# A gated state-space mixer with a ternary FFN: the product of a unit's own tokens accumulates in PSUM one step later, B's weights are split, and GpSimd waits for VectorE's product

## The edit

- `from_own(c)` runs one step later, between the two halves of the projection of x, and accumulates into the bank of the product with the previous tokens (`p_y`), after VectorE has scaled that bank and added `d_x` to it in place. `y_own`'s own bank is gone; the freed bank (`p_t_prev`) takes the transposes of the previous tokens, which had shared `p_t` with the others.
- The gate's SiLU goes to the tile y in SBUF instead of back to its bank; `gated` is one multiplication.
- B's weights are split in `b_hi` and a low part like the others (except in the first group), so that B is projected by three fp32r matmuls instead of one in fp32. C stays.
- VectorE does half of the exponents of a group (all of group 1), which ScalarE did.
- The FFN begins a step later (`FFN_FROM = 2`); the scale of the up projection is a column factor where the hidden values are split, instead of a row that VectorE multiplies in.
- GpSimd waits in each step, with `decayed`, until VectorE's product of decay and gram for unit b is done.
- SyncE issues all weights of a step ahead of the row loads.
- The last units use other banks and tiles, and the order of the tail is new.

```diff
         pbc = ps("p_bc")
-        pt = ps("p_t")
+        pt, pv = ps("p_t"), ps("p_t_prev")
         pg = ps("p_g")
-        pyo, pyp = ps("p_y_own"), ps("p_y_prev")
+        py = ps("p_y")
         po = ps("p_o")
         esuf = pg[:, 0:NH]
-        row_banks = (po, pyo, pyp, pt)
...
+        def split_width(n):
+
+            return IW if ITEMS[n][0] in ("x", "g", "o") else KH * P
+
+        def hi_of(n):
+            return whi[PLACE[n] % NSPLIT] if in_ring(n) else bhi
+
...
+        def turned(tokens):
+
+            return pv if tokens is prev else pt
+
+        def y_turned(u):
+
+            return pg if u == UNITS - 2 else pt
+
+        def x_own(u):
+
+            return raw(AT["x", u, 0])[:, 0:UW] if u == UNITS - 1 else xso[:, :]
+
+        def y_bank(u):
+
+            return px[1] if u == UNITS - 1 else py
+
+        def gate_bank(u):
+
+            return px[0] if u == UNITS - 1 else pg
+
+        last_y_turned = (pt, pv, pg, py)
+        last_out = (px[0][:, 0:HID // 2], pbc[:, 0:HID // 2])
...
                             weights(n)
+                    for n in ahead:
+                        weights(n)
                     if s % 2 == 0:
-                        for n in ahead[0:6]:
-                            weights(n)
-                        if 2 <= s - FFN_FROM + 1 < FPROJ:
-                            ffn_scale(s - FFN_FROM + 1)
-                    else:
-                        for n in ahead[0:6]:
-                            weights(n)
-                        if 2 <= s - FFN_FROM + 1 < FPROJ:
-                            ffn_scale(s - FFN_FROM + 1)
-                        if 2 <= (s + 1) // 2 < G:
-                            decay_rows((s + 1) // 2)
-                        for n in ahead[6:]:
-                            weights(n)
+                        if 2 <= (s - FFN_FROM + 2) // 2 < FPROJ // 2:
+                            gate_scale((s - FFN_FROM + 2) // 2)
+                    elif 2 <= (s + 1) // 2 < G:
...
+                def decayed(u):
+
+                    pool.wait_ge(m_done, u + 1)
 
...
                 for s in range(2, UNITS - 1):
-                    c = s - 2
+                    b, c = s - 1, s - 2
                     ahead = step_items(s + 1)
                     if s % 2 == 0:
+                        low(ahead[0])
+                        decayed(b)
+                        for n in ahead[1:6]:
+                            low(n)
                         ffn_loads(s)
-                        for n in ahead[0:6]:
-                            low(n)
                     else:
                         for n in ahead[0:2]:
                             low(n)
+                        decayed(b)
                         y_rstd(c // 2)
-                        for n in ahead[2:5]:
+                        ffn_loads(s)
...
                 def gate(u):
 
                     act.wait_ge(g_mm, 2 * (u + 1))
-                    act.activation(pg[:, :], pg[:, :], ACT.Silu).then_inc(gate_silu, 1)
+                    after(act, yt_mm, u - 1)
+                    act.activation(y[u % 2][:, :], gate_bank(u)[:, :], ACT.Silu).then_inc(gate_silu, 1)
 
...
-                def decays(g):
-                    act.wait_ge(under, 2 + g)
-                    act.activation(lm[g % 2][:, :, :], lm[g % 2][:, :, :], ACT.Exp, scale=-1.0).then_inc(decay, 1)
-
-                def first_decays(half):
-
-                    if half:
-                        act.wait_ge(under_dve, 2)
+                def decays(g, half):
+
+                    if exponents_by_vector(g, half):
+                        act.wait_ge(under_dve, 2 + g)
                     else:
-                        act.wait_ge(under, 2)
-                    part = lm[0][:, half * HPU:(half + 1) * HPU, :]
-                    act.activation(part, part, ACT.Exp, scale=1.0 if half else -1.0).then_inc(decay, 1)
+                        act.wait_ge(under, 1 + max(g, 1))
...
+                def exponents(g):
+
+                    dve.wait_ge(cum_in[g % 2], 16 * ((g + 1) // 2))
+                    for h in range(0 if exponents_by_vector(g, 0) else HPU, HPG):
+                        at = g * HPG + h
+                        last = dve.tensor_scalar(lm[g % 2][:, h, :], lm[g % 2][:, h, :], cum[:, at:at + 1], 0.0,
+                                                 ALU.subtract, ALU.min)
+                    last.then_inc(under_dve, 1)
...
-                def add_own(u):
-
+                    dve.tensor_tensor(by_head(y_bank(u)[:, :]), by_head(y_bank(u)[:, :]), heads(ecum, u),
+                                      ALU.mult).then_inc(y_scaled, 1)
+
+                def add_skip(u):
+
+                    dve.wait_ge(y_scaled, u + 1)
+                    dve.wait_ge(dx_done, u + 1)
+                    dve.tensor_tensor(y_bank(u)[:, :], y_bank(u)[:, :], dx[:, :], ALU.add).then_inc(y_skip, 1)
+
+                def gated(u):
                     dve.wait_ge(yo_mm, u + 1)
-                    dve.wait_ge(dx_done, u + 1)
-                    after(dve, yt_mm, u - 1)
-                    after(dve, sq_done, u - 1)
-                    dve.tensor_tensor(y[u % 2][:, :], pyo[:, :], dx[:, :], ALU.add).then_inc(y_sum, 1)
-
-                def add_prev(u):
-
-                    dst = y[u % 2][:, :]
-                    dve.wait_ge(y_scaled, u + 1)
-                    dve.wait_ge(y_sum, u + 1)
-                    dve.tensor_tensor(dst, pyp[:, :], dst, ALU.add).then_inc(y_whole, 1)
-
-                def gated(u):
-                    dst = y[u % 2][:, :]
-                    dve.wait_ge(y_whole, u + 1)
                     dve.wait_ge(gate_silu, u + 1)
-                    dve.tensor_tensor(dst, pg[:, :], dst, ALU.mult).then_inc(y_done, 1)
+                    dve.tensor_tensor(y[u % 2][:, :], y_bank(u)[:, :], y[u % 2][:, :], ALU.mult).then_inc(y_done, 1)
...
-                for s in range(2, UNITS - 1):
+                conv(BLOCKS)
+                gated(0)
+                conv(block_of(2, 0))
+                y_low(0)
+                x_dt_prev(1)
+                x_dt_own(1)
+                skip(1)
+                exponents(1)
+                decayed_gram(1)
+                for s in range(3, UNITS):
                     a, b, c = s, s - 1, s - 2
                     if s % 2 == 0:
                         scale_prev(c)
-                        add_own(c)
-                        add_prev(c)
+                        add_skip(c)
+                        exponents(a // 2)
+                        conv(BLOCKS * (a // 2))
                         gated(c)
+                        conv(block_of(a, 0))
+                        y_low(c)
+                        conv(block_of(a, 1))
+                        x_dt_prev(b)
+                        x_dt_own(b)
+                        skip(b)
                         decayed_gram(b)
-                        y_low(c)
-                        conv(BLOCKS * (a // 2))
-                        x_dt_prev(b)
-                        conv(block_of(a, 0))
-                        x_dt_own(b)
-                        conv(block_of(a, 1))
-                        skip(b)
-                        ffn(s - FFN_FROM)
                     else:
                         scale_prev(c)
-                        add_own(c)
-                        add_prev(c)
+                        add_skip(c)
+                        if s == 3:
+                            conv(block_of(2, 1))
+                        ffn(s - 1 - FFN_FROM)
                         gated(c)
                         conv(block_of(a, 0))
                         grams(b // 2)
                         y_low(c)
+                        conv(block_of(a, 1))
                         y_variance(c // 2)
                         x_dt_prev(b)
+                        x_dt_own(b)
+                        skip(b)
+                        ffn(s - FFN_FROM)
                         decayed_gram(b)
-                        ffn(s - FFN_FROM)
-                        x_dt_own(b)
-                        conv(block_of(a, 1))
-                        skip(b)
-                        add_group(c // 2)
+                        if s < UNITS - 1:
+                            add_group(c // 2)
 
...
                     after(pe, gram_done, g)
+                    if g > 0:
+                        wait_hi(pe, at)
+                        wait_lo(pe, at)
                     for t in range(2):
                         n = CHALO if t else T
                         for k in range(KH):
                             ks = slice((t * KH + k) * P, (t * KH + k + 1) * P)
-                            last = pe.matmul(pbc[:, t * T:t * T + n], raw(at)[:, ks], xf[:, k, T - n:T],
-                                             start=k == 0, stop=k == KH - 1)
+                            if g > 0 and t == 0:
+                                lo = lo_ring[at % NRING]
+                                for m, (w, a) in enumerate(((bhi, xh), (bhi, xl), (lo, xh))):
```

(168 more changed lines are left out.)

304 lines of the change are left out of this document (144 added, 160 removed).

## The computation

```python
zxbcdt = hidden_states @ in_proj_w.T          # 512 -> gate 8192, x 8192, B and C 1024 each, dt 128
xBC = jax.nn.silu(conv(xBC) + conv_b)         # causal, 4 taps, per channel
dt = jax.nn.softplus(dt + dt_bias); Adt = -jnp.exp(A_log) * dt
Gm = jnp.einsum('bcihn,bcjhn->bhcij', C, B)
Y_diag = jnp.einsum('bhcij,bcjhd->bcihd', Gm * L, xs)     # L = exp of sums of Adt, xs = x * dt
...
y = (Y_diag + Y_off).reshape(b, l + pad, NH, HD) + D_res  # Y_off: from the states, D_res = D * x
y = y * jax.nn.silu(gate)
yg = y.reshape(b, l, G, GROUP_SIZE)
var = jnp.mean(yg * yg, axis=-1, keepdims=True)
y = (yg * jax.lax.rsqrt(var + EPS)).reshape(b, l, DIN) * norm_w
return y @ out_proj_w.T
...
hidden = jax.nn.silu(x_flat @ gate_w.T) * (x_flat @ up_w.T)   # the FFN, 512 -> 1792 -> 512,
out_flat = hidden @ down_w.T                                  # weights of -1, 0, 1 with a scale for each row
```

## The kernel as it stood

| | before |
|---|---|
| median of 3 runs | 319.96 us (319.78 to 320.98) |
| profiled execution, span of the slowest core | 321.4 us |
| other cores in it | 314.8 to 318.0 us |
| TensorE matmul busy | 297.9 us (93%) |
| VectorE busy | 254.9 us (79%) |
| ScalarE busy | 262.0 us (82%) |
| GpSimd busy | 244.5 us (76%), idle before `w_lo` 59.9 us, nearly all for ScalarE's `w_hi` |
| DMA | 76.89 MB, mean 239 GB/s |

### Its profile

How to read it: one execution, slowest core, us unless ns; L and a number is a source line. 1 busy time by engine, 2 the same in 40 slices (tenths; PEclk the granted TensorE clock), 3 DMA queues, 4 the chain that set the end, 5 groups by cost and what they waited for, 6 DMA issues and landing times.

```text
span 321.4 us, 7676 instructions; the slowest of 8 cores (314.8 to 321.4 us)
## 1 busy us (share of the span) xinstructions
PE 297.9 (93%) x2256; PEld 259.3 (81%) x2256; DVE 254.9 (79%) x528; ACT 262.0 (82%) x490; POOL 244.5 (76%) x131
## 2 busy tenths in 40 slices
PE   5798898999999699999999989998999989997994
PEld 5698687887989589898898969887897969886683
DVE  3677995989769589997978885787978785779985
ACT  2588289999696979897989799897989899899361
POOL 3574276986969489793999849993999849997750
PEclk9999999999999989999999999999999999999999
DMA  6999989999999999939987897839863796400001
GB/s 172 318 340 354 235 224 334 240 315 312 301 330 321 248 309 318 317 133 293 364 311 284 257 300 240 294 120 301 327 199 133 232 348 229 164 13 0 3 0 35
DMA packets 20200, 76.89 MB, mean 239 GB/s; under 512 B 2240, under 2 KB 3904, under 8 KB 18880
## 3 DMA queue, kind: packets, MB, share of 16 engines
q1 hardware_dynamic: 18288, 65.32, 64.4%
q0 software_dynamic: 1728, 11.01, 10.5%
q10 hardware_dynamic: 144, 0.07, 0.1%
HBM read 76.06 MB, written 0.33 MB: 238 GB/s over the span
## 4 chain that ended last, share of the span: by engine, by line
PE 53%; DMA 20%; ACT 12%; issue 6%; DVE 5%; SPq 3%; ACTq 0%; DVEq 0%
PE p_x L1120 17%; DMA w_raw<-in_w_items 12%; PE p_o L1152 9%; DMA decay<-cum_rows_dram 6%; PE p_bc L1103 5%; PE p_g L1138 5%; PE p_y_own L1233 4%; PE p_y_prev L1222 3%; PE p_t L1191 3%; PE p_bc L1251 2%; ACT w_hi L496 2%; DMA cum_rows_dram<-cum_rows 2%; ACT L517 2%; SPq L327 2%; ACT y_hi L525 2%
## 5 line engine op out<-in xcount | busy, mean ns | idle before, releaser
L394 POOL TENSOR_TENSOR w_lo<-w_raw,w_hi 128x1024 fp32r<-128x1024 f32 (+1 forms) x95 | 228.1, 2425 | 59.9 <-ACT w_hi L496 59.5
L496 ACT ACTIVATE w_hi<-w_raw 128x1024 fp32r<-128x1024 f32 (+1 forms) x95 | 96.6, 1053 | 13.5 <-DMA w_raw<-in_w_items 9.0
L763 DVE SCALAR_TENSOR_TENSOR x_conv<-p_x,param_cols,x_conv 128x255 f32<-128x255 f32 (+2 forms) x192 | 77.5, 471 | 9.2 <-ACT x_conv L508 9.0
L1120 PE MATMUL p_x<-xn_hi,w_hi 128*128 128x256 f32 x256 | 73.9, 289 | 0.9 <-DVE x_conv L763 0.9
L1120 PE MATMUL p_x<-xn_hi,w_lo 128*128 128x256 f32 x256 | 72.4, 283 | 0.0
L1120 PE MATMUL p_x<-xn_lo,w_hi 128*128 128x256 f32 x256 | 72.4, 283 | 0.0
L1120 PEld LDWEIGHTS p_x<-xn_hi,w_hi 128*128 128x128 f32 x256 | 49.0, 191 | 1.8 <-issue 1.1
L1120 PEld LDWEIGHTS p_x<-xn_lo,w_hi 128*128 128x128 f32 x256 | 49.0, 191 | 0.3
L1120 PEld LDWEIGHTS p_x<-xn_hi,w_lo 128*128 128x128 f32 x256 | 49.0, 191 | 0.0
L508 ACT ACTIVATE x_conv<-p_x,param_cols 128x256 f32<-128x256 f32 x64 | 32.6, 565 | 9.5 <-PE p_x L1120 7.9
L778 DVE TENSOR_TENSOR decay<-decay,gram_own 128x1024 f32<-128x1024 f32 x16 | 37.3, 2331 | 0.1
(11 more groups left out here) (170 smaller groups left out, 570.6 us busy)
## 6 DMA issues: line engine op xcount, KB each, us to landing
w_raw<-in_w_items SPq DMA_DIRECT2D x104, 512.0 KB, 12.3
decay<-cum_rows_dram SPq DMA_DIRECT2D x7, 1024.0 KB, 8.4
ffn_w<-in_gate_t POOLq DMA_DIRECT2D x4, 896.0 KB, 10.1
ffn_w<-in_up_t POOLq DMA_DIRECT2D x4, 896.0 KB, 11.4
ffn_w<-in_down_t POOLq DMA_DIRECT2D x3, 1024.0 KB, 6.9
ffn_scale<-in_gate_s SPq DMA_DIRECT2D x4, 224.0 KB, 21.2
ffn_scale<-in_up_s SPq DMA_DIRECT2D x4, 224.0 KB, 13.9
x_tok<-in_x SPq DMA_DIRECT2D x2, 256.0 KB, 3.5
```

The source lines that it names most:

```text
L394: pool.tensor_tensor(lo_ring[n % NRING][:, cs], raw(n), whi[PLACE[n] % NSPLIT][:, cs].bitcast(F32), ALU.subtract).then_inc(lo_pool, 1)
L496: act.activation(whi[PLACE[n] % NSPLIT][:, cs], raw(n), ACT.Copy).then_inc(hi_act, 1)
L763: dve.scalar_tensor_tensor(dst[:, s:], src[:, 0:n - s], cw[:, col, TAPS - 1 - s:TAPS - s], dst[:, s:], ALU.mult, ALU.add).then_inc(taps, 1)
L1120: last = pe.matmul(bank[:, t * T:(t + 1) * T], w[:, ks], a[:, k, :], start=k == 0 and m == 0, stop=k == KH - 1 and m == 2)
```

## Timing with the edit

Change in run time: +24.1%.

The changed kernel takes 398.25 us (median of 10 runs, 395.08 to 399.82) where the kernel before, timed beside it, takes 320.71 us: a ratio of 1.241, 95% interval 1.237 to 1.245. It is slower by 77.5 us, far outside the forecast of 309 to 322 us. The spans of the eight cores are 388.7 to 393.5 us, so all of them lose alike.

A forecast was written before the change was run, and what follows sets the result against it. The prediction took TensorE to set the pace: 319.96 us, less 2 for B's matmuls, less 4 for gaps, plus 1 for y_lo, gives 315, taken as 315.5 for the reordered start and tail; range 309 to 322 us.

The forecast's parts named there:

- TensorE sets the pace, so what the others do costs little: From 240 to 280 us TensorE is busy 39.03 of 40 us; work leaving the other three engines brings little by itself.
- a small, even surcharge of 1.1 us per product of decay and gram: VectorE's product takes 2331 ns beside GpSimd, 1.22 us when it stands still; some 1.1 us per step leave VectorE.
- GpSimd's wait just fits and costs nothing on the path: GpSimd loses 1.2 us or more per step, plus about 8 us for B's low parts; zero on the path.
- late decay rows at 324 us: Decay rows fetched later, low parts or exponents late by 1.5 us per two steps: 324 us; slower given 0.18.
- Three split matmuls for B instead of one in fp32 save 2 us: In B's projection, 56 fp32 passes taking 12 us become 84 split matmuls taking 10 us; saved 2 us.
- TensorE's gaps give 4 us back, less 1 us: Of 11.4 us idle ahead of x's transposes, 4 us return, mostly in the tail; y_lo's thinner cover loses about 1 us.

## Looking back

### Why the prediction was wrong

**Main cause.** The change moves half of the decay exponents from ScalarE to VectorE, as operations from SBUF to SBUF, and puts them where GpSimd has just begun an unbroken run of six low parts. They were held until that run was over: eight exponents took 12.4 to 13.8 us where eight beside a still GpSimd took 1.65. Over the kernel the exponents took 84.4 us; with one wait added, by which GpSimd pauses until the eight are done, and nothing else changed, they took 16.7 us and the kernel 1.0007 of the time before, against 1.241 for the change as made. With those exponents alone put back on ScalarE it took 1.016. How the loss came about downstream: TensorE waited up to 10.3 us at a time, 50.4 us in six waits, for the gated product that stood behind the exponents, and at such waits the granted clock fell to half (0.51 in the mean of the 7 us in which one of them ended). Against the kernel with the added wait of GpSimd, TensorE was idle 44.5 us and busy 27.8 us more on the slowest core. On core 0, whose clock was 1.00 between the waits up to 293 us, it was idle 54.0 and busy 18.4 us more. So most of the loss is idle time. The rest is matmuls at a lower clock: half speed at the waits, and 0.81 in stretches where TensorE was busy throughout; how much each of the two cost isn't settled.

**TensorE sets the pace, so what the others do costs little.** This was the step that failed: the collisions of VectorE and GpSimd were put at zero on TensorE's path, and they cost the whole loss, 77.5 us. The forecast counted what left VectorE, whose busy time was 29.55 us of 40, and its sum had no term for the exponents that came to it. Contention was in it a small, even surcharge of 1.1 us per product of decay and gram, worked out from a mean of 2331 ns against 1.22 us. The distribution behind that mean (kernel before; shortest, median, longest) said otherwise:

```profile
L778 DVE TENSOR_TENSOR decay<-decay,gram_own x16: 1211/1252/6376, 33.6 to 307.5; 128x1024 f32<-128x1024 f32 x16
```

Nine of the 16 products paid next to nothing, six took 3.1 to 3.5 us, held for what was left of one low part, and one was held for two. A cost with such a tail is a wait, not a rate. Long runs of GpSimd weren't new: before, it already worked off five to eight low parts without a gap, once eight in 18.93 us. New was that eight operations within SBUF stood in a row at the begin of such a run. Whether one of them is held for the rest of it or one after the other for a low part each, they are through only when it is over.

**GpSimd's wait just fits and costs nothing on the path.** This held: with the wait in and the exponents out of the way the kernel took 0.9954 of the time before. In the change as made, leaving the wait out made it worse, 411.8 us in a single run, and three products took 16.3 us and one 17.5, each behind seven low parts; with the wait each product took 1.21 to 1.27 us. What the wait is worth with the exponents out of the way wasn't tested. The wait looks guilty in the profile, with 117 us of GpSimd's idle time put down to it (42.6 us with the exponents out of the way). Most of that idle time was a consequence: VectorE came late to the product because its exponents had been held by GpSimd itself.

**The rival that was named, late decay rows at 324 us.** The forecast's strongest case against itself had the decay rows fetched a step later, and low parts or exponents late by 1.5 us per two steps. The rows weren't the cause: they landed in 7.0 us, against 8.4 before, and no engine's idle time in the profile after is put down to them. Exponents did come late, but for another reason, and the loss was some twenty times the 4 us of that case.

**Three split matmuls for B instead of one in fp32 save 2 us.** This holds about. Before, B and C of a group took 2.62 to 2.65 us from their first matmul to the first of the next projection. With the exponents moved to the point where GpSimd stands still, the same span plus the fp32 product with the previous tokens ahead of it took 3.11 us (150.64 to 153.75); that product alone takes 0.86 us (168.03 to 169.09 with one FFN matmul of 0.20 us behind it). So 2.25 us are left for B and C, 0.4 us less, 2.8 us over seven groups.

**TensorE's gaps give 4 us back, less 1 us.** Not seen in the change as made. With the collision out of the way the rest of the change is worth 0.5% (0.9954, interval 0.9922 to 0.9987), 1.5 us instead of the 5 net (2 + 4 - 1) of the forecast's sum. TensorE's gaps did shrink, from 23.5 us to 16.0 in the profiles, but its busy time rose from 297.9 to 303.5 us, in spite of the cheaper B. Which part of the change brought that isn't settled by these runs, nor why the kernel with the exponents back on ScalarE was slower than this one (1.016 against 0.9954).

### What to carry to other kernels

When work is moved to an engine because it has idle time, ask what it collides with at that moment: an operation of VectorE within SBUF beside a busy GpSimd cost here at least what was left of one low part and at times the rest of GpSimd's run, not its own 0.27 us, and eight in a row cost the rest of the run either way. Look at shortest, median and longest before using a mean, since a long tail marks a wait. Where such work has to stay on VectorE, gather it at one point and let GpSimd stand still there for a few microseconds; here that took 398 us to 321.

### What the runs showed of the hardware

- A single operation of VectorE can be held for much more than one of GpSimd's: one exponent of 0.27 us lasted 12.4 us beside five w_lo in a row (four times), and with GpSimd's wait left out one product of 1.2 us lasted 16.3 us beside seven. In two other groups the same exponents were held for one w_lo of 2.4 us each, five in turn. What decides between the two isn't settled. In all four groups with the long hold GpSimd had issued a load of FFN weights directly ahead of its run (at 78.26, 126.96, 177.55 and 227.07 us), and so it had ahead of the seven that held the product, and ahead of the two that held a product in the kernel before (at 124.69 us); in the two others it hadn't. On all eight cores of all six profiled kernels it is the same: holds that outlast one low part stand only in runs directly behind such a load, and there they last to the run's end. No run here changes that alone, so it isn't shown to be the reason.
- GpSimd doesn't pay for exponents that it holds: six w_lo took 14.00 us beside them (2.33 each), and five took 11.86 us (2.37 each) in the run in which GpSimd paused for the exponents. The hold isn't one-sided for all that: in the kernel before, the product of 114.19 us got its turn at the end of a low part, and GpSimd's y_rstd behind it took 1.56 us instead of 0.56.
- Operations of VectorE with an input in PSUM were not held: scaling `p_y` took 0.69 us inside the run of six, as elsewhere.
- The Trainium skill, TensorE: Matmul & The Clock Gate, section "Part 1: The HAM clock gate", says that activity releases the throttle and idleness brings it back. The trace agrees for the level of 0.50 (1.2 GHz): on core 7 the clock was 0.51 in the mean from 193 to 200 us, behind a wait in which TensorE did nothing from 190 to 193, and on core 0 it was 0.51 from 185 to 195 us and 1.00 in the 37 us before.
- Core 7 stood at 0.81 from 175 to 185 us with TensorE busy for all of it, and was back at 0.81 from 200 to 205. That is neither 2.4 nor 1.2 GHz, and no run here shows what brings it. The mean of 0.85 over that core is a mixture of 1.00, 0.81 and 0.50.
